# Four transformer blocks: the next block's first-chunk q, k and v behind the MLP, products of rounded halves first

## What was changed

- The projections of the next block's first chunk leave the MLP of the second chunk: k and q come right behind it, v behind the transposes of the second chunk's norm. Warm instructions: `WARM` counts matmuls, and each stands as two in the trace; 12 and 7 become 3 and 1.
- ScalarE's and VectorE's work on that q, k and v moves with them; the biased copy of q is formed later than its rounded one.
- `project_part` and the first tile of the MLP run all products with h_hi first, as each half of it is rounded, and those with h_lo behind them.
- In blocks 1 and 3 one of three transfers of the second chunk's k is issued on ScalarE's queue.
- 4 instead of 6 peaks before the step loop; six extra peaks in it instead of four, at other steps. Four steps lose their warm matmul.
- GpSimd adds the bias row to chunk 0 before it forms rstd of chunk 1.

```diff
 HALF = G * GM
-AHEAD = 2
-EARLY = GM + AHEAD
+EARLY = GM
 HALVES_ORDER = [(0, m) for m in range(EARLY)]
...
 STEPS = U + LEAD + LAGV
-EXTRA_AT = (LEAD + 2, LEAD + 6, LEAD + 10, LEAD + 14)
-NORM_AT, QKV_AT = 3, 5
-WARM = (16, 8, 3, 12, 7, 0, 8, 5)
+EXTRA_AT = tuple(LEAD + n for n in (1, 5, 9, 13, 21, 29))
+NORM_AT = 3
+WARM = (16, 8, 3, 3, 1, 0, 8, 5)
 WARM_LAST = 12
...
         def v_bank(l, c):
-            return OB if c else PK[2] if l == 0 else W[0]
+            return OB if c else PK[2] if l == 0 else W[1]
...
                 for r, part, ready in ((0, 0, "k_rounded"), (2, 0, "k_rounded"), (1, 1, "k_split")):
+                    if r == 2 and c and l in (1, LAST):
+                        continue
                     sp.wait_ge(S[ready], seq(l, c))
...
                     rsqrt(l, 0, c)
-                for c in range(chunks(l)):
-                    add_row(l, 0, c)
+                    if c < chunks(l):
+                        add_row(l, 0, c)
                 if l == LAST:
...
                     parts = H // POOL_HEADS // 2
+                    pool.wait_ge(S["z_ready"], norm(l, 0, 1))
                     scale_dist(0)
...
-            def project_part(bank, at, c, done, parts=DT):
-
-                for i in range(parts):
-                    for t in range(DT):
-                        col = slice(at + P * i, at + P * (i + 1))
-                        for n, (w, a) in enumerate(((wqkv_hi, h_hi), (wqkv_hi, h_lo), (wqkv_lo, h_hi))):
-                            last = mm(ps[:, bank, NC * i:NC * (i + 1)], w[:, t, col], a[:, c, t, :],
-                                      start=(t == 0 and n == 0), stop=(t == DT - 1 and n == 2))
+            def wait_rounded(l, which, c, t):
+                pe.wait_ge(S["h_rounded"], DT * (norm(l, which, c) - 1) + t + 1)
+
+            def project_part(bank, at, c, done, parts=DT, fresh=None):
+
+                for t in range(DT):
+                    if fresh:
+                        wait_rounded(*fresh, t)
+                    for n, w in enumerate((wqkv_hi, wqkv_lo)):
+                        for i in range(parts):
+                            mm(ps[:, bank, NC * i:NC * (i + 1)], w[:, t, at + P * i:at + P * (i + 1)], h_hi[:, c, t, :],
+                               start=(t == 0 and n == 0 and i == 0), stop=False, skip_group_check=True)
+                if fresh:
+                    pe.wait_ge(S["h_ready"], norm(*fresh))
+                for t in range(DT):
+                    for i in range(parts):
+                        last = mm(ps[:, bank, NC * i:NC * (i + 1)], wqkv_hi[:, t, at + P * i:at + P * (i + 1)], h_lo[:, c, t, :],
+                                  start=False, stop=(t == DT - 1), skip_group_check=True)
                 last.then_inc(S[done], 1)
             def project_k(l, c):
-                pe.wait_ge(S["h_ready"], norm(l, 0, c))
                 if c == 0:
                     pe.wait_ge(S["wqkv_split"], 1 if l == 0 else l + DT + 1)
-                project_part(K_BANK[c], D, c, "k_summed", 1 if l == 1 else DT)
+                project_part(K_BANK[c], D, c, "k_summed", 1 if l == 1 else DT, (l, 0, c))
...
                     pe.wait_ge(S["max_cleared"], 1)
+                if gg == 0:
+                    pe.wait_ge(S["v_stored"], seq(l, 0))
                 if gg < G:
...
                 for s in range(STEPS):
-                    if s < LEAD:
+                    if GM <= s < LEAD:
                         keep_warm(TS[1], 1)
...
                     pe.wait_ge(S["hid_split"], n - MLP_RING)
-                terms = [(w, a, t) for t in range(DT) for w, a in ((w1_hi, h_hi), (w1_hi, h_lo), (w1_lo, h_hi))]
+                terms = [(w, h_hi, t) for t in range(DT) for w in (w1_hi, w1_lo)] + [(w1_hi, h_lo, t) for t in range(DT)]
                 for k, (w, a, t) in enumerate(terms):
+                    if f == 0 and a is h_hi:
+                        wait_rounded(l, 1, c, t)
+                    elif f == 0:
+                        pe.wait_ge(S["h_ready"], norm(l, 1, c))
                     last = mm(ps[:, hid_bank(n), 0:NC], w[:, t, P * f:P * (f + 1)], a[:, c, t, :], start=(k == 0), stop=(k == len(terms) - 1))
...
             def mlp(l, c):
-                pe.wait_ge(S["h_ready"], norm(l, 1, c))
                 if c == 0:
...
                         turn_normed(l + 1, 0, 0)
-                    if c == 1 and f == QKV_AT:
-                        project_k(l + 1, 0)
-                        project_q(l + 1, 0)
-                        project_v(l + 1, 0)
...
             for l in range(1, L):
-                pe.wait_ge(S["k_split"], seq(l, 0))
-                keep_warm(TS[0], WARM[3])
+                project_k(l, 0)
+                project_q(l, 0)
+                keep_warm(W[0], WARM[3])
                 turn_normed(l, 0, 1)
-                keep_warm(TS[0], WARM[4])
+                project_v(l, 0)
+                keep_warm(PK[0], WARM[4])
                 project_k(l, 1)
...
+            def affine(l, dst, at, bank):
+
+                for t in range(DT):
+                    last = A(dst[:, t, :], ps[:, bank, NC * t:NC * (t + 1)], ACT.Identity, scale=qk_par[:, l // 2, at, t:t + 1],
+                             bias=qk_par[:, l // 2, at + 1, t:t + 1])
+                return last
+
...
                 to = stage[:, at, :, toks(c)]
+                src = ps[:, bank, :].rearrange("p (t n) -> p t n", t=DT)
+                act.wait_ge(S[which + "_summed"], seq(l, c))
                 if l in (0, 2):
-                    act.wait_ge(S[which + "_summed"], seq(l, c))
                     if l == 0 and c == 0:
...
                         act.wait_ge(S[which + "_split"], seq(l, 0))
-                    for dst, done in ((to, "_rounded"), (ps[:, bank, :].rearrange("p (t n) -> p t n", t=DT), "_biased")):
-                        for t in range(DT):
-                            last = A(dst[:, t, :], ps[:, bank, NC * t:NC * (t + 1)], ACT.Identity, scale=qk_par[:, l // 2, at, t:t + 1],
-                                     bias=qk_par[:, l // 2, at + 1, t:t + 1])
-                        last.then_inc(S[which + done], 1)
+                    affine(l, to, at, bank).then_inc(S[which + "_rounded"], 1)
                 else:
-                    act.wait_ge(S[which + "_summed"], seq(l, c))
-                    src = ps[:, bank, :].rearrange("p (t n) -> p t n", t=DT)
                     if l == 1 and which == "k":
...
+            def bias_part(l, at, bank, which):
+
+                if l in (0, 2):
+                    affine(l, ps[:, bank, :].rearrange("p (t n) -> p t n", t=DT), at, bank).then_inc(S[which + "_biased"], 1)
+
...
                 round_part(l, c, 2, K_BANK[c], "k", 1.0)
+                if l in (1, LAST) and c:
+                    load_k_again(l, c)
+                bias_part(l, 2, K_BANK[c], "k")
+
+            def load_k_again(l, c):
+
+                act.wait_ge(S["k_rounded"], seq(l, c))
+                heads = KV if l == 1 else H
+                act.dma_start(ring_rows(k_ring, 2)[:, 0:heads, toks(c)].bitcast(F32), k_parts(l, 0, c)).then_inc(k_loaded[c], 16)
...
+
+            def bias_q(l, c):
+                if c < chunks(l):
+                    bias_part(l, 0, Q_BANK[c], "q")
...
                         round_normed(l + 1, 0, 0)
-                    if c == 1 and f == QKV_AT:
-                        round_k(l + 1, 0)
-                        round_q(l + 1, 0)
...
                 round_q(0, c)
+                bias_q(0, c)
             exp0(0)
...
             for l in range(1, L):
+                round_k(l, 0)
+                round_q(l, 0)
                 round_normed(l, 0, 1)
+                bias_q(l, 0)
                 round_k(l, 1)
                 round_q(l, 1)
+                bias_q(l, 1)
                 if l < LAST:
...
                             norm_mod(l + 1, 0, 0)
-                        if f == QKV_AT:
-                            split_k(l + 1, 0)
-                            split_q(l + 1, 0)
-                            store_values(l + 1, 0)
...
                 norm_stats(l, 0, 1)
+                if l != 2:
+                    split_k(l, 0)
                 norm_scale(l, 0, 1)
+                if l == 2:
+                    split_k(l, 0)
+                else:
+                    split_q(l, 0)
                 norm_mod(l, 0, 1)
+                if l == 2:
+                    split_q(l, 0)
+                store_values(l, 0)
                 split_k(l, 1)
...
                     early_max(l, EARLY_BEFORE[0])
```

## The computation

```python
for l in range(4):                                  # 1 head, then 3 blocks of 16 heads of 16
    h = norm(x) * (1 + scale1[l](cond)) + shift1[l](cond)
    q, k, v = h @ wq[l], h @ wk[l], h @ wv[l]       # block 1: 4 heads of k and v; blocks 0 and 2 have biases, block 2 gains
    s = q @ k.T / sqrt(head_dim)                    # block 3: - torus_dist * torus_scale[head], and the mask
    x = x + gate1[l] * (softmax(s) @ v @ wo[l])
    h = norm(x) * scale2 + shift2
    x = x + gate2[l] * (gelu(h @ w1[l] + b1) @ w2[l] + b2)   # 256 -> 1024 -> 256
```

## The kernel as it stood

| | before |
|---|---|
| median of 3 runs | 414.62 us (413.96 to 425.55) |
| profiled execution, time | 413.97 us |
| its span, slowest core | 412.2 us (cores 407.9 to 412.2) |
| TensorE busy | 368.0 us, 89% |
| VectorE, ScalarE, GpSimd busy | 64%, 53%, 36% |
| q_ring<-stage, issue to landing | 4.1 us, x15 |
| k_ring<-stage, issue to landing | 3.7 us, x12 |

### One profiled run, no edit

How to read it: one execution, slowest core, us unless ns; L and a number is a source line. 1 busy time by engine, 2 the same in 40 slices (tenths; PEclk the granted TensorE clock), 3 DMA queues, 4 the chain that set the end, 5 groups by cost and what they waited for, 6 DMA issues and landing times. The chain is left out here.

```text
span 412.2 us, 7536 instructions; the slowest of 8 cores (407.9 to 412.2 us)
## 1 busy us (share of the span) xinstructions
PE 368.0 (89%) x2828; PEld 299.5 (73%) x2828; DVE 264.1 (64%) x612; ACT 216.8 (53%) x464; POOL 149.5 (36%) x239
## 2 busy tenths in 40 slices
PE   8598999999899999899987999999999877888776
PEld 6596768988777666699985776765889766545566
DVE  0934287747987675276549978754475539997452
ACT  4275253521566667645432756667554129878152
POOL 1796264100267008360020393029150108655010
PEclk9989999999999999999989999999999998999999
DMA  7997049933352000000606441000002364000000
GB/s 200 323 340 247 2 108 214 190 99 92 108 206 78 2 2 2 0 2 2 153 14 159 136 135 47 0 5 2 6 0 65 91 183 149 2 0 2 2 1 25
DMA packets 13272, 34.98 MB, mean 85 GB/s; under 512 B 1754, under 2 KB 9243, under 8 KB 11180
## 3 DMA queue, kind: packets, MB, share of 16 engines
q1 hardware_dynamic: 13236, 34.51, 29.3%
HBM read 26.70 MB, written 0.28 MB: 65 GB/s over the span
## 5 line engine op out<-in xcount | busy, mean ns | idle before, releaser
L1166 ACT ACTIVATE probsT<-ps 128x512 f32<-128x512 f32 x128 | 73.4, 600 | 38.8 <-PE ps L833 36.0
L489 POOL TENSOR_TENSOR rstd<-veps,neg_half 128x2 f32<-128x2 f32 x15 | 10.5, 700 | 162.8 <-DVE veps L1384 138.3
L833 PE MATMUL ps<-q_ring,k_ring 128*128 128x256 f32 x256 | 55.5, 301 | 3.0 <-ACT probsT L1166 1.8
L833 PEld LDWEIGHTS ps<-q_ring,k_ring 128*128 128x128 f32 x256 | 42.0, 189 | 15.6 <-ACT probsT L1166 8.6
L1512 DVE TENSOR_REDUCE neg_max<-ps 128x1 f32<-128x512 f32 x64 | 42.0, 685 | 15.4 <-PE ps L785 15.4
L519 POOL TENSOR_TENSOR w_lo<-w,w_hi 128x256 fp32r<-128x256 f32 x64 | 47.5, 771 | 0.0
L1223 ACT ACTIVATE hid_hi<-ps,vec 128x256 fp32r<-128x256 f32 x56 | 26.6, 474 | 35.5 <-PE ps L1007 35.4
L1502 DVE TENSOR_REDUCE neg_part<-ps 128x2 f32<-128x512 f32 x64 | 39.7, 681 | 3.0 <-PE ps L777 3.0
L640 PE MATMUL ps<-ones 128*128 128x128 f32 x256 | 37.9, 300 | 2.9 <-DVE msq L1693 1.3
L640 PEld LDWEIGHTS ps<-ones 128*128 128x128 f32 x256 | 35.2, 214 | 4.2 <-DVE msq L1693 1.3
L1110 ACT ACTIVATE h_hi<-hf 128x256 fp32r<-128x256 f32 x30 | 12.5, 417 | 46.5 <-DVE hf L1404 45.9
(11 more groups left out here) (161 smaller groups left out, 876.0 us busy)
## 6 DMA issues: line engine op xcount, KB each, us to landing
w<-in_w SPq DMA_DIRECT2D x8, 1024.0 KB, 6.6
q_ring<-stage SPq DMA_DIRECT2D x15, 256.0 KB, 4.1
ada_rest<-in_ada_w SPq DMA_DIRECT2D x1, 3584.0 KB, 27.6
w_qkv<-in_wqkv SPq DMA_DIRECT2D x4, 768.0 KB, 6.4
k_ring<-stage SPq DMA_DIRECT2D x12, 256.0 KB, 3.7
q_ring<-zeros_ones SPq DMA_DIRECT2D x5, 512.0 KB, 8.3
k_ring<-zeros_ones SPq DMA_DIRECT2D x5, 512.0 KB, 18.7
w_o<-in_wo SPq DMA_DIRECT2D x3, 512.0 KB, 3.3
```

The lines of the kernel that those rows point to most:

```text
L833: last = mm(ps[:, TS[u % 2], NC * j:NC * (j + 1)], k_ring[:, k_head(l, i), P * kt:P * (kt + 1)], q_ring[:, c, i, :], start=True, stop=True)
L1166: A(probsT[:, prob_tile(u), :], ps[:, TS[u % 2], :], ACT.Exp).then_inc(S["exp_done"], 1)
```

## Expected

The prediction took TensorE as the limit where the change acts. It summed -12.1 (MLPs), -3 (earlier k, first MLP products) and +1.5 (attention) to -13.6 us, giving 401 us, range 397 to 407.

## Measured

Run time went down by 2.6%.

The changed kernel is faster: the ratio of its times to those of the kernel before is 0.974, 95% interval 0.971 to 0.977. The 397 to 407 us of the prediction hold the time; at 401 us it asked for some 2.5 us more than came.

The account below looks back on a forecast made before the run.

Parts of the forecast that it names:

- forecast 12.1: The three MLP pairs: without the first chunk's q, k and v they end 3.5, 4.3 and 4.3 us earlier, 12.1 in all.
- little would come back: Behind the MLPs: the moved projections replace warm matmuls in TensorE's hole, so little of the 12.1 us returns.
- the term beside it: Second chunk's k starting sooner over three blocks, and the MLPs' first products: 3 us gained.
- the stall (1 to 4 us): Behind the MLPs: late q transfers, 4.1 us to land, stall early peaks and the second chunk's q and v 1 to 4 us.
- its old 19.7 us: Block 2: the distance from the MLP's end to the first group's joined maxima was expected to stay at 19.7 us.
- The rival that it named: Blocks 1 and 2: late q transfers delay second chunk's q, split and all maxima 4 us; 409 us; chance within 2% 0.13.
- The 1.5 us that attention was to give back: Attention: with two early maxima fewer it gives back about 1.5 us.
- an overrun of 0.6 us: Behind the MLP, before the second chunk's k: the 14 warm matmuls overran h_lo by about 0.6 us.

## Afterwards

### Why the prediction was right, and where a step missed

The mean span of the 8 cores in the profiled executions was 410.1 us before and 399.6 us after; the times that a kernel took are those of its slowest core. The main cause of the gain is the one forecast: the first chunk's q, k and v left the MLPs, where TensorE had no gap, for a stretch in which it had run matmuls of ones. The three pairs of MLPs fell from 101.8 to 89.6 us, by 12.2 us (forecast 12.1), and with the projections put back into them they measured 101.8 us again, and the kernel took 407.9 to 408.8 us instead of 402.7 to 404.1 us. Of the 10.5 us of mean span the move brings 7.9 us when it is made alone and 5.7 us on top of the rest; the rest without the move brings 4.8 us.

The prediction failed where it said that little would come back, and in the term beside it: it credited 3 us for the second chunk's k starting sooner and for the first products of the MLPs. k did start sooner, 5.8 to 5.9 us behind the MLPs in blocks 1, 2 and 3 and not 6.5, 7.6 and 7.2 us (medians of the cores). But between k and attention of blocks 1 and 2 stands the first chunk's q, now projected late: the early peaks, the first row-maxima products, read it, and TensorE waits for its landing, 4.0 us in block 2, with the second chunk's q and v behind that wait. The stretches from the MLPs to attention (in block 3 to the scores) changed by +0.4, +1.8 and -0.6 us: 1.6 us lost, not 3 us gained. The prediction named the stall (1 to 4 us) and then let it cost nothing, by holding block 2's distance from the MLP to the first joined maxima at its old 19.7 us and adding the 3 us all the same. The distance became 21.0 us (median of cores; 19.4 before). The rival that it named, late q transfers that hold back all maxima by 4 us in blocks 1 and 2, thus acted in block 2, at 1.6 us; in block 1 the distance stayed (16.0 us, 15.9 before). Two runs bear on this. With the projections back in the MLPs and all else as changed, the three stretches are 17.9, 20.9 and 13.8 us: there the earlier k, together with two early maxima fewer, pays 4.9 us. With the early peaks moved behind the second chunk's q and v, so that these run in the wait, the kernel took 399.2 to 400.3 us, and the first maxima were joined after 18.1 us in block 2: the mean span fell by 3.9 us. So the missing 3 us were to be had in blocks 1 and 2 by that order of work. Why block 3 gained only 0.6 us, with k 1.3 us sooner, stays open.

A part of the wait's price is TensorE's clock. Behind the idle 4 us it was at 1.2 GHz for most of 8 us (mean granted clock 0.64 of full speed); 15 matmuls of ones in the wait kept it at 2.4 GHz and shortened block 2's stretch from 24.8 to 23.6 us, with everything waiting as long as before. The kernel's time with them, 402.3 to 403.3 us, can't be told from the 402.7 to 404.1 us without. The prediction had no term for that clock.

The 1.5 us that attention was to give back for two early maxima fewer measured 0.4 + 1.1 us. But the term was counted on one side only: with six early peaks, the old extra ones and the loop's warm matmuls put back, attention became 0.9 us shorter and the stretches ahead of it 3.1 us longer (1.1 to 1.2 us in block 1 on the cores whose clock held there, 1.4 us in block 2 in the mean), since two more reductions stand on VectorE between q and the first joined maxima (eight take 4.86 us, six 3.68). In sum the fewer early maxima gain here.

A gain that wasn't in the sum is 1.4 us ahead of the first MLP: block 0's first k products with h_hi don't wait for h_lo. With the old order of products alone put back this stretch was 54.7 us and not 52.9. From the first rounding of h_hi to that MLP, cores at full clock took 36.3 to 36.4 us before and 35.1 to 35.8 us after, so the order itself gives some 0.8 us; the clock, which in the kernel before fell to half for 3.4 us on four cores, cost these another 1.2 to 1.6 us. That the time came this near to 401 us owes something to luck: this unforeseen gain covers a part of the 4.6 us that were missing behind the MLPs.

One row was misread. The 14 warm matmuls that took 3.19 us, from which the prediction took an overrun of 0.6 us, ran at half clock on that core (core 5, granted clock 0.51); where the clock was full, as on core 0, they took 1.73 us, and k started 7.4 us behind the MLP and not 8.15. The rows are of the kernel before, a stretch of core 5 (its length, busy time and instructions of each engine, granted clock, DMA share, GB/s), then the warm matmuls of core 0:

```profile
208.50:212.00 3.50, 3.50 (x19) 3.50 (x18) 1.84 (x4) 0.83 (x2) 0.92 (x1) 0.51 0.00 0
```

```profile
206.43 1.73 PE L640 MATMUL ps<-ones 128*128 128x128 f32 x14
```

The sum by what was measured is -12.2 for the MLPs, +1.6 behind them, +1.5 in attention, -1.4 at the start: -10.5 us of mean span, against -13.6 forecast. What the row addition and the k transfer on ScalarE's queue are each worth wasn't tried.

### What to carry to other kernels

Work on the engine that never idles, moved into a stretch where that engine only keeps warm, shortens the stretch that it leaves by its full length (12.2 us here), but its results come later: follow the moved work to its consumer, transfers included, and see what stands behind that consumer in the same engine's order. If the consumer must wait, put independent work ahead of it; here putting q and v ahead of two early peaks gained almost 4 us more. And a head start that ends in the same wait isn't to be added to the sum: two gains on one stretch count once, up to the next thing that arrives.

### What the runs showed of the hardware that was not expected

- A wait of 4.0 us with TensorE idle was followed by a mean granted clock of 0.64 over 8 us. The lower clock cost 1.2 us beyond the wait: so much shorter was the stretch with matmuls of ones in the wait.
- Much shorter gaps were followed by it too. In block 1 of the kernel after, TensorE of core 7 was busy for 5.66 of 6.5 us, with one gap of 0.84 us, and then ran the next 13.5 us at half clock (0.51); core 5, busy for the same 5.66 us, kept its clock, and reached its first join 3 us sooner behind the MLP (15.7 against 18.7 us). Its row follows core 7's two (columns: stretch and its length, busy time and instructions of TensorE's matmuls and weight loads, VectorE, ScalarE and GpSimd, granted clock, DMA share, GB/s); what sets them apart stays open.

```profile
83.00:89.50 6.50, 5.66 (x47) 5.37 (x46) 5.63 (x16) 1.81 (x4) 0.69 (x1) 0.96 0.45 131
89.50:103.00 13.50, 12.60 (x56) 11.92 (x57) 7.61 (x15) 1.32 (x3) 0.00 (x0) 0.51 0.42 122
```

```profile
89.50:103.00 13.50, 10.52 (x75) 9.08 (x74) 10.38 (x20) 3.65 (x6) 0.00 (x0) 1.00 0.51 156
```
